# Weights in split transfers on two queues, weights of later stages loaded during the routing, the rows to scatter held in SBUF, and a 26-bit bisection

## The chip, the cores and the metric

The kernel runs on one core of a Trainium2 chip. The metric is the device time of one execution in microseconds (us), first to last instruction of that core and what lies around it. Before the change three runs took 6074.57, 6079.31 and 6082.56 us; their median, 6079.31 us, is the time to beat.

## The reference

The network is a small vision tower over 64 images of 224x224, each 196 tokens of 192 features, all in float32:

```python
h = tok(x)                               # patches 16x16x3 -> 192
h = h + L0_attn(layernorm(h))            # 8 heads, relative position bands, and an MLP
h = h + L0_ffn(layernorm(h))             # routed: 8 experts, 192 -> 768 -> 192
h = h + L1_attn(layernorm(h))            # 12 heads, rotary, causal
h = h + L1_ffn(layernorm(h))             # top-k routed rows, attention, MLP
```

The routed part bears on the change. Each of the 12544 tokens goes to the expert of its largest softmax probability, and each expert takes at most 1960 tokens, those of highest probability:

```python
capacity = int(1.25 * N / E)
probs = softmax(xf @ switch_w + switch_b)
prob_max, routes = probs.max(-1), probs.argmax(-1)
rank = place within the expert by (-prob_max)
keep = rank < capacity
buf[routes, rank] = xf                        # kept rows
o = gelu(buf @ w1 + b1) @ w2 + b2
out = where(keep, o[routes, rank], xf) * prob_max
```

## The kernel before, in words

Five engines run programs of their own, written out by hand, and meet at semaphores: SyncE (SP) issues nearly all transfers, GpSimd (POOL) the indirect ones, ScalarE (ACT) the images' loads. There is no scheduler: the order in the source is the order on the engine. Four stages follow one another, with a barrier of all engines between two:

- Stage A (`stage_a`), image by image in a software pipeline: patches to tokens, the first attention and its MLP. It leaves each image's rows (`h1`, and `xf`, normalised) and router logits in DRAM. At its start SP issues 17 loads of weights by `load_all` (L133 to L137, called at L303). One semaphore counts them all, and PE, ACT, POOL and DVE each wait for the whole count before they do more than set constants (L392 and following, L437, L539). `load_x`, the first image's load, stands behind that wait on ACT.
- Stage B (`stage_b`): routing. `lg` holds all logits as 98x128x8. DVE finds each token's expert and probability, then bisects, for all experts at once, the bit pattern of the lowest probability that still fits: `BITS` = 30 rounds of the loop at L1294 to L1304, each with one small matmul on PE that sums a count over the partitions (L1249 to L1251). Two prefix sums give every token its slot. Then POOL scatters the rows: in 16 rounds it copies four index pairs (L1228), issues eight indirect transfers of 98 rows (L1234), and waits for all eight. Their source is one of four small tiles, `b_xrow0` to `3`, that SP fills from DRAM one image at a time (L1217).
- Stage C (`stage_c`): the experts, in pairs, each with four batches of 512 rows. Per batch: rows in (`c_xs`), eight transposes (`flip`), 12 matmuls of 128x512 up, gelu on ACT, 24 matmuls down, rows out by POOL. SP loads `c_ident` and then, at the first batch of each expert, `w1` (97x1536), `w2` (128x1152) and `b2` ahead of the rows (L1385 to L1389).
- Stage D (`stage_d`), again image by image: the second attention and the last layer. Its start is SP's `load_all` of 23 weights (L1728); all engines wait for them, and behind them on SP stand the loads of slots, gains and `h1` that the first gather on POOL (L1793) and the first rows need.

Many weights have 97 partitions: 96 features and a row that carries the bias. Token tiles have 98.

Of the kernel before, what the change touches and what calls it, by code (L numbers as in the profile page):

```python
# [32 lines left out]
T = 98  # L33
F = 96
# [97 lines left out]

def load_all(sp, pairs, arrived):  # L133

    for tile, dram in pairs:
        sp.dma_start(tile, dram).then_inc(arrived, 16)  # L136
    sp.wait_ge(arrived, 16 * len(pairs))  # L137

def stage_a(nc, dr):  # L140

    with ExitStack() as ctx:
# [66 lines left out]

        weights_in = sem("a_weights_in")  # L210
# [91 lines left out]
        def _(sp):  # L302
            load_all(sp, [(ident[:], dr["ident"]), (basis[:], dr["basis"]), (we[:], dr["we"]), (be[:], dr["be"]),  # L303
                          (wq[:], dr["wq"]), (wk[:], dr["wk"]), (wv[:], dr["wv"]), (wo[:], dr["wo"]),
                          (w1[:], dr["w1"]), (w2[:], dr["w2"]), (b2[:], dr["b2"]), (ws[:], dr["ws"]),
                          (n1[:], dr["n1"]), (n2[:], dr["n2"]), (wq_t[:], dr["wq_t"]), (wpos[:], dr["wpos"]),
                          (vpar[:], dr["vpar"])], weights_in)
# [82 lines left out]
        def _(pool):  # L390
# [3 lines left out]
            pool.wait_ge(weights_in, 16 * 17)  # L394
# [41 lines left out]
        def _(act):  # L436
            act.wait_ge(weights_in, 16 * 17)  # L437
            act.wait_ge(consts_set, 9)
# [90 lines left out]
            for n in range(-1, 6):  # L529
                half(Half(0, n))  # L530
# [7 lines left out]
        def _(pe):  # L538
            pe.wait_ge(weights_in, 16 * 17)  # L539
# [319 lines left out]
        def _(dve):  # L859
# [16 lines left out]
            dve.wait_ge(weights_in, 16 * 17)  # L876
# [261 lines left out]
def stage_b(nc, dr, scattered):  # L1138
# [6 lines left out]
    with ExitStack() as ctx:  # L1145
# [31 lines left out]
        xrow = [sb(f"b_xrow{n}", [T, 2, D]) for n in range(4)]  # L1177
        idx = [sb(f"b_idx{n}", [T, 2], INT32) for n in range(4)]
# [20 lines left out]
        x_in = [sem(f"b_x_in{n}") for n in range(4)]  # L1199
        idx_done = [sem(f"b_idx_done{n}") for n in range(4)]  # L1200
        row_free = [sem(f"b_row_free{n}") for n in range(4)]
        BITS = 30
# [1780 lines left out]
```

## Time and profile before

| | us |
|---|---|
| median of three runs | 6079.31 |
| profiled execution, own time | 6081.32 |
| its span, first to last instruction | 6079.7 |
| stage A | 0 to 2176.8 |
| of this, until the weights of A are in | 0 to 65.99 |
| stage B, routing | 2179.4 to 2375.95 |
| stage B, scatter | 2375.95 to 2596.1 |
| stage C | 2599.0 to 3258.0 |
| of this, until the first matmul-engine instruction | 2599.0 to 2629.06 |
| stage D | 3263.7 to 6079.7 |
| of this, until the first matmul-engine instruction | 3263.7 to 3373.37 |

Busy over the span: PE 5326.6 us (88%), DVE 2975.1 (49%), ACT 1950.6 (32%), POOL 842.0 (14%). The profile's rows of "busy tenths" cut the span in 40 slices of 152 us. A row of the timeline gives the start in us, the duration in us, the engine, the line, the operation, the tiles written and read and the count of merged instructions; in brackets stands the engine's idle time before it and what ended that. "SPq" is SP's issue of a transfer; its duration is that of issuing, so a long one is an issue that was held up. A row of the windows gives the stretch, its length, busy time and count of each engine, the granted clock of TensorE as a share of 2.4 GHz, the mean busy share of 16 DMA engines, and GB/s.

### The profile page before, as it was taken

The page shows a single profiled execution, that of the slowest core. Times are in us where ns is not written, and L with a number is a line of the kernel's source. Part 1 is how long each engine was busy: PE and PEld are TensorE (multiplying, and loading weights), DVE is VectorE, ACT ScalarE, POOL GpSimd, SP SyncE. Part 2 cuts the span into 40 slices and gives each one's busy share as a digit, 9 for nine tenths or more (in the row PEclk, how much of TensorE's full clock was granted, in tenths as well). Part 3 has the DMA queues.
Part 4 walks back from the last instruction along what each step waited for, and adds up shares of the span by engine and source line. Part 5 has one row for each costly group of instructions (what it writes and reads, how often), then busy time and mean ns, then how long its engine had stood idle before and what let it go on. Part 6 is the DMA issues. An engine that isn't in the chain of part 4 may idle for free. (4 is left out here: it accounts for less than half of the span.)

```text
span 6079.7 us, 115432 instructions
## 1 busy us (share of the span) xinstructions
PE 5326.6 (88%) x47102; PEld 4488.7 (74%) x47102; DVE 2975.1 (49%) x9892; ACT 1950.6 (32%) x3270; POOL 842.0 (14%) x999
## 2 busy tenths in 40 slices
PE   4999999999999921069994699999999999999998
PEld 3888888888888820046662588888888888888887
DVE  1454444544454454001110366666666666666665
ACT  1443344343434300011110133333333333333333
POOL 0111111111111102500000111111111111111110
PEclk9999999999999955589997699999999999999998
DMA  3334343344344301211110000000000000000000
GB/s 105 114 110 121 115 120 113 115 120 120 110 118 116 116 8 34 89 62 54 55 56 32 15 13 11 10 12 11 11 11 11 11 10 12 11 10 12 11 11 5
DMA packets 266653, 334.40 MB, mean 55 GB/s; under 512 B 45587, under 2 KB 240812, under 8 KB 266570
## 3 DMA queue, kind: packets, MB, share of 16 engines
q1 hardware_dynamic: 242506, 262.81, 15.0%
q10 hardware_dynamic: 9216, 38.54, 2.0%
q0 software_dynamic: 14848, 31.88, 1.6%
q8 instruction: 60, 0.98, 0.1%
q14 instruction: 23, 0.19, 0.0%
HBM read 176.54 MB, written 156.60 MB: 55 GB/s over the span
## 5 line engine op out<-in xcount | busy, mean ns | idle before, releaser
L1440 PE MATMUL c_ps<-c_xT,c_w 97*128 97x512 f32 x768 | 338.1, 597 | 6.1 <-DVE c_xT L1463 6.1
L1809 POOL TENSOR_TENSOR d_rr<-d_vv,d_half_neg 98x2 f32<-98x2 f32 x64 | 44.5, 696 | 1747.0 <-DVE d_vv L2751 1747.0
L1413 ACT ACTIVATE c_gT<-c_ps 128x512 f32<-128x512 f32 x192 | 114.6, 597 | 528.5 <-PE c_ps L1440 528.5
L1440 PEld LDWEIGHTS c_ps<-c_xT,c_w 97*128 97x128 f32 x768 | 145.8, 191 | 177.5 <-issue 177.5
L581 PE MATMUL a_ps<-a_we,a_xin 128*98 128x192 f32 x1536 | 265.7, 330 | 2.4 <-issue 2.4
L1426 PE MATMUL c_ps<-c_ident,c_xs 128*96 128x128 f32 x256 | 34.1, 277 | 266.5 <-DMA c_xs<-rows 266.5
L1450 PE MATMUL c_ps<-c_w,c_gT 128*128 128x192 f32 x1536 | 258.0, 328 | 3.1 <-ACT c_gT L1413 3.1
L1450 PEld LDWEIGHTS c_ps<-c_w,c_gT 128*128 128x128 f32 x1536 | 248.7, 190 | 10.1 <-issue 6.3
L581 PEld LDWEIGHTS a_ps<-a_we,a_xin 128*98 128x98 f32 x1536 | 246.5, 166 | 3.4 <-issue 3.0
L1426 PEld LDWEIGHTS c_ps<-c_ident,c_xs 128*96 128x96 f32 x256 | 29.6, 128 | 282.8 <-DMA c_xs<-rows 267.5
L492 ACT ACTIVATE a_bT<-a_ps,a_n 96x196 f32<-96x196 f32 x128 | 46.8, 414 | 487.7 <-PE a_ps L557 487.7
L1463 DVE COPY c_xT<-c_ps 96x1024 f32<-96x1024 f32 x32 | 39.1, 1221 | 324.4 <-PE c_ps L1426 324.4
L572 PE MATMUL a_ps<-a_eT,a_wk 97*128 97x196 f32 x1024 | 186.9, 336 | 0.0
L572 PE MATMUL a_ps<-a_eT,a_wq 97*128 97x196 f32 x1024 | 183.5, 333 | 0.0
L572 PEld LDWEIGHTS a_ps<-a_eT,a_wk 97*128 97x128 f32 x1024 | 167.6, 190 | 16.5 <-issue 16.3
L930 DVE COPY a_vx<-a_ps 98x384 f32<-98x384 f32 x64 | 35.7, 558 | 294.5 <-PE a_ps L564 294.5
L572 PEld LDWEIGHTS a_ps<-a_eT,a_wq 97*128 97x128 f32 x1024 | 174.9, 193 | 0.0
L455 ACT ACTIVATE a_band<-a_ps 98x1576 f32<-98x1576 f32 x64 | 95.1, 1486 | 235.1 <-PE a_ps L602 235.1
L1934 ACT ACTIVATE d_aT<-d_ps,d_c,d_g 96x196 f32<-96x196 f32 x128 | 58.4, 505 | 343.1 <-PE d_ps L1994 343.1
L481 ACT ACTIVATE a_pT<-a_ps 98x1568 f32<-98x1568 f32 x64 | 94.5, 1477 | 218.2 <-PE a_ps L749 218.2
L572 PE MATMUL a_ps<-a_bT,a_w 97*128 97x196 f32 x768 | 160.6, 347 | 0.8 <-ACT a_bT L492 0.8
L2757 DVE TENSOR_SCALAR d_xh<-d_hm,d_mv,d_rr 98x192 f32<-98x192 f32 x128 | 135.5, 1098 | 51.9 <-POOL d_rr L1809 51.9
(396 smaller groups left out, 13621.6 us busy)
## 6 DMA issues: line engine op xcount, KB each, us to landing
band_rows<-a_band SPq DMA_DIRECT2D x128, 603.3 KB
a_pos<-band_rows SPq DMA_DIRECT2D x128, 600.2 KB
a_xin<-in_x ACTq DMA_DIRECT2D x64, 588.0 KB, 3.7
rows<-a_zero SPq DMA_DIRECT2D x32, 678.0 KB
c_xs<-rows SPq DMA_DIRECT2D x32, 384.0 KB
rows<-c_yo POOLq DMA_DIRECT2D x32, 384.0 KB, 2.9
h_rows<-a_h SPq DMA_DIRECT2D x64, 147.0 KB
xf_rows<-a_xf SPq DMA_DIRECT2D x64, 147.0 KB
```

What stands on the lines that cost most here:

```text
L455: act.activation(band[im][:, 0:4, :], ps[0:T, 1:5, 0:2 * BAND], ACT.Copy).then_inc(band0_copied, 1)
L481: act.activation(pT1[im][:], ps[0:T, 0:4, 0:2 * SEQ], ACT.Exp, scale=DK0 ** -0.5).then_inc(exped_1, 1)
L492: last = act.activation(bT[im][0:F, k, :], ps[0:F, 7, k * SEQ:(k + 1) * SEQ], ACT.Identity, scale=n2[:, k:k + 1])
L572: last = pe.matmul(ps[:, bank + (m - m0) // 2, at:at + SEQ], w[:, k, m * 128:(m + 1) * 128], src[:, k, :], start=(k == 0), stop=(k == 1))
L581: last = pe.matmul(ps[0:T, 5, c * D:(c + 1) * D], xin[im][:, k, c * T:(c + 1) * T], we[:, k, :], start=(k == 0), stop=(k == 5))
L1413: act.activation(gT[n % 2][:, m, :], ps[:, UP + at % UPS, :], ACT.Gelu).then_inc(gelued, 1)
L1426: last = pe.transpose(ps[0:F, k, s * 128:(s + 1) * 128], xs[n % 2][:, s, k * F:(k + 1) * F], ident[:])
L1440: last = pe.matmul(ps[:, UP + at % UPS, :], w1[e2][:, k, m * 128:(m + 1) * 128], xT[n % 2][:, k, :], start=(k == 0), stop=(k == 1))
L1450: last = pe.matmul(out, gT[n % 2][:, m, s * 128:(s + 1) * 128], w2[e2][:, m, :], start=(m == 0), stop=(m == M - 1))
L1809: pool.tensor_tensor(rr[im][:], vv[im][:], half_neg[:, 0:2], ALU.pow).then_inc(hm_scaled, 1)
L1934: last = act.activation(aT[im][0:F, k, :], ps[0:F, 5, k * SEQ:(k + 1) * SEQ], ACT.Identity, scale=g2[:, k:k + 1], bias=c2[:, k:k + 1])
L2757: last = dve.tensor_scalar(xh[im][:, c, :], hm[im][:, c, :], mv[im][:, c, 0:1], rr[im][:, c:c + 1], ALU.subtract, ALU.mult)
```

## The change

It has five parts.

1. A new function `load` splits a tile's load in two where its partitions are no multiple of 16: the first 96 of 97 or 98 in one transfer, the rest in a second. Stage A's weights go by it, nine tiles on SP and eight on ACT, and ACT issues the first image's load ahead of them, before its wait.
2. Stage D's 23 weight tiles are allocated after stage A and stay until the end (`held`). ACT issues their loads in stage B behind its one exponential (37 transfers), and waits for them there at the end of the stage. Stage D's `load_all` is gone; stage C uses the same identity.
3. The first two experts' `w1`, `w2`, `b2` are loaded by ACT in stage B too (unsplit), and SP's first eight row loads of stage C stand without weight loads before them. The later experts' loads stay on SP where they were.
4. All 64 images' `xf` rows are loaded into one tile `b_xrow` (98x128x192) by eight transfers on SP, issued before the routing is computed. POOL then issues 128 indirect transfers, written out without a loop, with the slot tile itself as index; from the ninth on each waits for the one eight before it.
5. `BITS` is 26 and the bisection starts from `FLOOR` = 0x3C000000 (0.0078) instead of 0. A largest probability of eight is at least 0.125.

```diff
+def load(eng, tile, dram, arrived):
+    whole = tile.shape[0] // 16 * 16
+    eng.dma_start(tile[0:whole], dram[0:whole]).then_inc(arrived, 16)
+    if whole < tile.shape[0]:
+        eng.dma_start(tile[whole:tile.shape[0]], dram[whole:tile.shape[0]]).then_inc(arrived, 16)
...
 # stage_a, sync
-            load_all(sp, [(ident[:], dr["ident"]), (basis[:], dr["basis"]), (we[:], dr["we"]), (be[:], dr["be"]),
...
+            load(sp, wq_t, dr["wq_t"], weights_in)
+            load(sp, wpos, dr["wpos"], weights_in)
...
+            load(sp, b2, dr["b2"], weights_in)
 # stage_a, scalar
-            act.wait_ge(weights_in, 16 * 17)
-            act.wait_ge(consts_set, 9)
...
-            for n in range(-1, 6):
+            load_x(Half(0, -1))
+            load(act, we, dr["we"], weights_in)
...
+            load(act, ws, dr["ws"], weights_in)
+            act.wait_ge(weights_in, W_IN)
+            act.wait_ge(consts_set, 9)
+            for n in range(6):
 # stage_b
-        BITS = 30
+        PARTS = 8
+        BITS = 26
+        FLOOR = 0x3C000000
 # stage_b, sync
+            for n in range(PARTS):
+                at = slice(IMAGES // PARTS * n, IMAGES // PARTS * (n + 1))
+                sp.dma_start(xrow[:].rearrange("p (i c) f -> p i (c f)", c=2)[:, at], dr["xf"].rearrange("i p f -> p i f")[:, at]
+                             ).then_inc(x_in, 16)
             sp.wait_ge(slots_done, 1)
...
-            with sp.Fori(0, IMAGES // 4) as i:
-                for n in range(4):
-                    sp.wait_ge(row_free[n], i + 1)
-                    sp.dma_start(xrow[n][:].rearrange("p c f -> p (c f)"),
-                                 dr["xf"][bass.ds(4 * i + n, 1)].rearrange("a p f -> (a p) f")).then_inc(x_in[n], 16)
 # stage_b, gpsimd
+            pool.wait_ge(x_in, 16 * PARTS)
             pool.wait_ge(slots_done, 1)
-            for n in range(4):
-                pool.sem_inc(row_free[n], 1)
-            with pool.Fori(0, IMAGES // 4) as i:
...
+            for n in range(COLS):
+                if n >= 8:
+                    pool.wait_ge(scattered[n % 8], 16 * (n // 8))
+                pool.sem_inc(fence, 1)
+                pool.indirect_dma_start(out=dr["rows"], out_offset=bass.IndirectOffsetOnAxis(ap=slot[:, n:n + 1], axis=0),
+                                        in_=xrow[:, n, :], in_offset=None).then_inc(scattered[n % 8], 16)
+            for n in range(8):
+                pool.wait_ge(scattered[n], 16 * (COLS // 8))
 # stage_b, scalar
             act.activation(ex[:], ex[:], ACT.Exp).then_inc(exped, 1)
+            for name, tile in held.items():
+                load(act, tile, dr[name], held_in)
+            for e in range(2):
+                act.dma_start(expert[0][e][:], dr["we1"][e]).then_inc(w_in[e], 16)
+                act.dma_start(expert[1][e][:], dr["we2"][e]).then_inc(w_in[e], 16)
+                act.dma_start(expert[2][e][:], dr["be2"][e]).then_inc(w_in[e], 16)
+            act.wait_ge(held_in, 16 * loads(held.values()))
+            for e in range(2):
+                act.wait_ge(w_in[e], 48)
 # stage_c, sync
-            sp.dma_start(ident[:], dr["ident"]).then_inc(loaded, 16)
...
+            for n in range(NB):
+                rows_in(0, n)
+            with sp.Fori(1, E // 2) as i:
 # stage_d, sync
-            load_all(sp, [(tile[:], dr[name]) for tile, name in weights], weights_in)
```

Three places where the order of instructions moves. On SP, in the loads at the program's start (`a_` tiles are stage A's, sizes are partitions x elements); before, the third to the 14th of 17 loads:

```order
L136 DMA a_we<-in_we 128x1152
L136 DMA a_be<-in_be 98x192
L136 DMA a_wq<-in_wq 97x1024
L136 DMA a_wk<-in_wk 97x1024
L136 DMA a_wv<-in_wv 97x384
L136 DMA a_wo<-in_wo 97x384
L136 DMA a_w1<-in_w1 97x768
L136 DMA a_w2<-in_w2 128x576
L136 DMA a_b2<-in_b2 98x192
L136 DMA a_ws<-in_ws 97x16
L136 DMA a_n1<-in_n1 96x2
L136 DMA a_n2<-in_n2 96x2
```

and after, all of SP's:

```order
L136 DMA a_wq_t<-in_wq_t 64x1536
L136 DMA a_wpos<-in_wpos 64x256
L136 DMA a_vpar<-in_vpar 64x8
L136 DMA a_ident<-in_ident 128x128
L136 DMA a_basis<-in_basis 128x788
L136 DMA a_wk<-in_wk 96x1024
L138 DMA a_wk<-in_wk 1x1024
L136 DMA a_w1<-in_w1 96x768
L138 DMA a_w1<-in_w1 1x768
L136 DMA a_w2<-in_w2 128x576
L136 DMA a_b2<-in_b2 96x192
L138 DMA a_b2<-in_b2 2x192
```

Ahead of SP's `a_wqp` transfer stand now nine tiles in 12 transfers; no row has 97 partitions any more. The rest went to ACT.

On SP, from the end of stage B's tables to the first rows of stage C (`slots` and `gains` are stage B's tables in DRAM, `c_` tiles stage C's; rows named ISA and branches are register work); before:

```order
L1376 DMA c_ident<-in_ident 128x128
L1380 UNCONDITIONAL_BRANCH
L1380 ISA
L1385 ISA
L1385 DMA c_w1_0<-in_we1 97x1536
L1386 ISA
L1386 DMA c_w2_0<-in_we2 128x1152
L1387 ISA
L1387 DMA c_b2_0<-in_be2 128x192
L1388 ISA
L1389 ISA
L1389 DMA c_xs_0<-rows 128x768
```

and after:

```order
L1239 DMA b_xrow<-xf_rows 98x8x384 x8
L1242 DMA slots<-b_slot 98x128
L1243 DMA gains<-b_gain 98x128
L1172 UNCONDITIONAL_BRANCH
L1396 UNCONDITIONAL_BRANCH
L1404 DMA c_xs_0<-rows 128x768
L1404 DMA c_xs_1<-rows 128x768
```

Four transfers ahead of the first `c_xs` are gone, and the loads of `b_xrow` stand ahead of the two tables instead of behind them.

On SP, at the entry to stage D; before, the last nine of the 23 weight loads and the first image's own three loads:

```order
L136 DMA d_uo<-in_uo 97x384
L136 DMA d_um<-in_um 97x384
L136 DMA d_w1<-in_u1 97x1536
L136 DMA d_w2<-in_u2 128x1152
L136 DMA d_b2<-in_ub2 98x192
L136 DMA d_g1<-in_g1 96x2
L136 DMA d_c1<-in_c1 96x2
L136 DMA d_g2<-in_g2 96x2
L136 DMA d_c2<-in_c2 96x2
L1742 DMA d_idx_0<-slots 98x2
L1753 DMA d_gain_0<-gains 98x2
L1758 DMA d_h1_0<-h1_rows 98x384
```

and after, from the end of stage C's rows on:

```order
L1409 COMPARE_AND_BRANCH
L1370 UNCONDITIONAL_BRANCH
L1748 UNCONDITIONAL_BRANCH
L1763 DMA d_idx_0<-slots 98x2
L1774 DMA d_gain_0<-gains 98x2
L1779 DMA d_h1_0<-h1_rows 98x384
L1763 DMA d_idx_1<-slots 98x2
L1774 DMA d_gain_1<-gains 98x2
```

All 23 weight loads are gone from here, and the three loads that the first image needs follow the stage's branch.

## Rows read from the trace of the kernel before

**Rows 1.** The page's slices of 152 us: busy tenths, granted clock, DMA share.
```profile
PE   4999999999999921069994699999999999999998
PEclk9999999999999955589997699999999999999998
DMA  3334343344344301211110000000000000000000
```
**Rows 2.** Windows (columns as told above) at the program's start.
```profile
0.00:3.00 3.00, 0.00 (x0) 0.00 (x0) 1.71 (x5) 0.00 (x0) 1.47 (x6) 1.00 0.29 62
3.00:6.00 3.00, 0.00 (x0) 0.00 (x0) 2.60 (x8) 0.00 (x0) 0.00 (x0) 1.00 0.86 315
6.00:60.00 54.00, 0.00 (x0) 0.00 (x0) 0.73 (x5) 0.00 (x0) 0.00 (x0) 1.00 0.09 32
```
**Rows 3.** DMA view, 0 to 66 us: packets, MB, share; an issue's KB, landing.
```profile
q1 hardware_dynamic: 1852, 3.36, 15.9%
a_xin<-in_x ACTq DMA_DIRECT2D x1, 588.0 KB, 3.8
```
**Rows 4.** Timeline of the start.
```profile
8.16 14.85 SPq L136 DMA_DIRECT2D a_wv<-in_wv  x1
65.99 5.33 PE L544 MATMUL a_ps<-a_wpos,a_wq_t 64*96 64x32 f32 x32 [65.99 <-DMA a_vpar<-in_vpar]
```
**Rows 5.** Timeline of the routing: rounds 2 and 30, and its last instruction.
```profile
2206.65 0.17 DVE L1296 CAST b_bit_i<-b_bit_f 98x8 int32<-98x8 f32 x1 [0.41 <-DVE b_bit_f L1303]
2330.79 0.17 DVE L1296 CAST b_bit_i<-b_bit_f 98x8 int32<-98x8 f32 x1 [0.38 <-DVE b_bit_f L1303]
2375.66 0.29 DVE L1335 TENSOR_TENSOR b_slot<-b_slot_f,b_spare 98x128 int32<-98x128 f32 x1
```
**Rows 6.** Windows: the routing, and the first loads of `b_xrow` and scatters.
```profile
2187.00:2376.00 189.00, 28.10 (x78) 16.65 (x78) 139.83 (x245) 1.06 (x1) 0.00 (x0) 0.52 0.00 0
2379.00:2382.00 3.00, 0.00 (x0) 0.00 (x0) 0.00 (x0) 0.00 (x0) 1.16 (x1) 0.50 0.42 141
```
**Rows 7.** Timeline of the scatter: parts of two rounds of eight, the last scatter.
```profile
2382.03 0.96 POOL L1234 DMA_INDIRECT rows<-b_xrow,b_idx  x1 [0.30 <-issue]
2389.59 0.95 POOL L1234 DMA_INDIRECT rows<-b_xrow,b_idx  x1 [0.30 <-issue]
2392.87 0.55 POOL L1228 COPY b_idx<-b_slot 98x2 int32 x4 [2.32 <-DMA rows<-b_xrow,b_idx]
2394.23 0.96 POOL L1234 DMA_INDIRECT rows<-b_xrow,b_idx  x1 [0.81 <-issue]
2595.11 0.95 POOL L1234 DMA_INDIRECT rows<-b_xrow,b_idx  x1 [0.30 <-DMA rows<-b_xrow,b_idx]
```
**Rows 8.** Tile `b_xrow`: time from a scatter's issue to its landing.
```profile
DMA to landing us min/median/max: 2.3/2.3/3.1
```
**Rows 9.** Timeline at the entry to stage C.
```profile
2599.04 0.37 SPq L1376 DMA_DIRECT2D c_ident<-in_ident  x1
2607.89 39.45 SPq L1389 DMA_DIRECT2D c_xs<-rows  x4
2629.06 1.94 PE L1426 MATMUL c_ps<-c_ident,c_xs 128*96 128x128 f32 x8 [266.45 <-DMA c_xs<-rows]
```
**Rows 10.** Timeline at the entry to stage D.
```profile
3269.13 12.74 SPq L136 DMA_DIRECT2D d_wv<-in_dv  x1
3270.77 0.14 DVE L2455 MEMSET d_minus<- 128x98 f32 x1
3365.28 1.04 POOL L1793 DMA_INDIRECT d_yx<-rows,d_idx  x1 [101.47 <-issue]
3373.37 0.86 PE L1994 MATMUL d_ps<-d_ident,d_xe 98*96 98x98 f32 x4 [117.69 <-DVE d_xe L2496]
```
**Rows 11.** Windows: stage D's pipeline as it fills, and the first full stretch.
```profile
3365.00:3400.00 35.00, 18.48 (x146) 14.86 (x150) 9.80 (x26) 4.08 (x5) 9.50 (x10) 0.65 0.13 34
3400.00:3440.00 40.00, 34.21 (x262) 27.88 (x258) 11.81 (x34) 6.82 (x12) 1.75 (x2) 0.62 0.02 5
3440.00:3474.00 34.00, 31.85 (x246) 24.16 (x247) 15.29 (x46) 7.79 (x19) 0.00 (x0) 0.60 0.00 1
```

More of the change, by code:

```diff
@@ L130, in allocators, with loads @@
     return sb, sb2, sem, sem2
+def load(eng, tile, dram, arrived):
[3 more added lines that the diff above has]
+        eng.dma_start(tile[whole:tile.shape[0]], dram[whole:tile.shape[0]]).then_inc(arrived, 16)
+def loads(tiles):
+    return sum(2 if tile.shape[0] % 16 else 1 for tile in tiles)
 def load_all(sp, pairs, arrived):
@@ L1135, in _, with stage_b @@
                 half(Half(0, n))
-def stage_b(nc, dr, scattered):
+def stage_b(nc, dr, scattered, held, held_in, expert, w_in):
     W = E * COLS
@@ L1176, in stage_b @@
         slot = sb("b_slot", [T, COLS], INT32)
-        xrow = [sb(f"b_xrow{n}", [T, 2, D]) for n in range(4)]
-        idx = [sb(f"b_idx{n}", [T, 2], INT32) for n in range(4)]
+        xrow = sb("b_xrow", [T, COLS, D])
         ps = ctx.enter_context(nc.psum_tensor("b_ps", [128, 8, 512], FP32))
@@ L1198, in stage_b @@
         fence = sem("b_fence")
-        x_in = [sem(f"b_x_in{n}") for n in range(4)]
-        idx_done = [sem(f"b_idx_done{n}") for n in range(4)]
-        row_free = [sem(f"b_row_free{n}") for n in range(4)]
-        BITS = 30
+        x_in = sem("b_x_in")
+        PARTS = 8
+        BITS = 26
+        FLOOR = 0x3C000000
         block = ctx.enter_context(nc.Block())
@@ L1277, in _ @@
             dve.memset(flat1[:], 1.0)
-            dve.memset(bound[:], 0)
+            dve.memset(bound[:], FLOOR)
             dve.memset(bit_f[:], float(2 ** (BITS - 1)))
@@ L2828, in _, with last_stage_weights @@
                 half(Half(0, n))
+def last_stage_weights(nc, ctx):
+    KR, CH = K_ROUTED, H1N // 4
+    shapes = {
+        "ident": [128, 128],
+        "rope": [128, SEQ],
+        "twice": [128, 128],
+        "causal": [T, 2, T],
+        "earlier": [T, 2, SEQ],
+        "places": [T, KR],
+        "blocks": [F, 2, 6, KR],
+        "dq": [FB, 2, CH * 128],
+        "dk": [FB, 2, CH * 128],
+        "dv": [FB, 2, D],
+        "dp": [FB, 2, D],
+        "uq": [FB, 2, D],
+        "uk": [FB, 2, D],
+        "uvz": [FB, 2, D + 1],
+        "uo": [FB, 2, D],
+        "um": [FB, 2, D],
+        "u1": [FB, 2, HID],
+        "u2": [128, 6, D],
+        "ub2": [T, D],
+        "g1": [F, 2],
+        "c1": [F, 2],
+        "g2": [F, 2],
+        "c2": [F, 2],
+    }
+    return {name: ctx.enter_context(nc.sbuf_tensor(f"held_{name}", shape, FP32)) for name, shape in shapes.items()}
 def build(nc, dr):
     with ExitStack() as ctx:
-        scattered = [ctx.enter_context(nc.semaphore(f"b_scattered{n}")) for n in range(4)]
+        scattered = [ctx.enter_context(nc.semaphore(f"b_scattered{n}")) for n in range(8)]
         y_out = [ctx.enter_context(nc.semaphore(f"c_y_out{n}")) for n in range(2)]
         gathered = [ctx.enter_context(nc.semaphore(f"d_gathered{n}")) for n in range(2)]
+        held_in = ctx.enter_context(nc.semaphore("held_in"))
+        w_in = [ctx.enter_context(nc.semaphore(f"c_w_in{n}")) for n in range(2)]
         stage_a(nc, dr)
-        stage_b(nc, dr, scattered)
-        stage_c(nc, dr, y_out)
-        stage_d(nc, dr, gathered)
+        held = last_stage_weights(nc, ctx)
+        with ExitStack() as inner:
+            expert = [[inner.enter_context(nc.sbuf_tensor(f"c_{name}_{e}", shape, FP32)) for e in range(2)]
+                      for name, shape in (("w1", [FB, 2, HID]), ("w2", [128, HID // 128, D]), ("b2", [128, D]))]
+            stage_b(nc, dr, scattered, held, held_in, expert, w_in)
+            stage_c(nc, dr, y_out, held["ident"], expert, w_in, held_in, loads(held.values()))
+        stage_d(nc, dr, gathered, held, held_in)
 def dram_views(nc, given):
```

111 lines of the change are left out of this document (49 added, 62 removed).

## The prediction, made before the change was run

> **What bounds the kernel now.** I read the page's slices first. TensorE is busy nine tenths or more of nearly every slice, but for slices 15 to 18 and slices 22 and 23, and the first has only four tenths [rows 1]. The loops of stages A, C and D are bound by TensorE, and the change does not touch them; what it touches is the joints. So I read next, by windows, timeline and DMA view, what ends the wait at each joint, and looked for work that would be late next.
>
> At the start no compute engine but for constants works before 65.99 us, when the last weight's landing releases PE [rows 4]. The windows say why: 315 GB/s at a DMA share of 0.86 between 3 and 6 us, then 32 GB/s at 0.09 for 54 us [rows 2]. 
> **Stage A's weights.** The weights are 3.36 MB [rows 3], and the first image's 588 KB now comes in front of them: 0.60 MB, 3.96 in all. Up to 6 us the rows give 3 x 62 + 3 x 315 GB/s = 1.13 MB [rows 2]. The other 2.83 MB at 315 GB/s take 9.0 us, to 15.0; 0.5 us for the tail of small transfers gives 15.5. SP issues 12 transfers and ACT 14 at about 0.4 us each (0.37 for c_ident) [rows 9], so issuing, some 6 us, is not later. From there on the order of dependent work (the weights' products, the zeroing of pads, embedding) is the same, so it all moves: 65.99 - 15.5 = **50.5 us**. Ends: at 141 GB/s, the rate of the stretch in rows 6 with its first latency in it, the 2.83 MB end at 26 and the gain is 40; at a share of 1.0 (315 / 0.86 = 366 GB/s) they end at 13.7 and it is 52.
>
> Does a split really spread the rows? The 98-row loads of b_xrow ran at a share of 0.42 over 3 us with the wait for the first byte in it [rows 6], the 97-row ones at about one engine's. 
> **Stage B, routing.** Rounds 2 to 30 start from 2206.65 to 2330.79: 28 periods, 4.434 us each [rows 5]. Four fewer: **17.7 us**. Each round waits on the one before, so nothing hides any of it, and the starting value costs one constant. During the routing DMA now works where its share was 0.00 [rows 6]: 9.6 MB of rows, 3.5 MB of stage D's weights and 2.5 MB of two experts (sizes from the tiles' shapes), 15.6 MB. At 141 GB/s these take 111 us; the two 97-row tiles w1 of 0.6 MB each go at the 32 GB/s of rows 2 beside them, 37 us. The routing leaves 2375.95 - 2187 - 17.7 = 171 us. So POOL's new wait for the rows and ACT's for the weights are over before the slots are there, by 60 us or more. If the cover were gone, each further us of transfer would be one us of delay; behind POOL's wait stand only the scatters, behind ACT's only the barrier, 161 us later still. What the traffic does to DVE's rounds no row shows; stage A's loop runs under a DMA share of 0.3 to 0.4 [rows 1] with TensorE still nine tenths busy, so I take 0, with ends -0 and +5 us.
>
> **Stage B, scatter.** From the last slot at 2375.95 [rows 5] to the last scatter's end at 2596.06 are 220.1 us [rows 7], 128 scatters. Within a round they follow each other at 0.96 + 0.30 = 1.26 us (2389.59 - 2382.03 over six steps); a round's joint costs more, since POOL waits for all landings (2.32 us), copies indices (0.55) and waits again (0.81) [rows 7]. The change leaves the 1.26: 128 x 1.26 = 161.3, and 1.0 us for the first start, 162.3. The new wait, for the transfer eight before, looks back 10.1 us, and a landing takes 2.3 to 3.1 us [rows 8], so it holds nothing. Gain **57.8 us**. Whether a wait and an increment ahead of every scatter lengthen the gap is not quite settled: of two scatters of one pair (L1231 to L1236) the first already stands behind waits and an increment, and the six steps, three of each kind, are 1.26 on average [rows 7]. Ends: 0 and, if each pays the 0.81 of a round's first scatter in place of 0.30, +65.
>
> **Entry to stage C.** SP began at 2599.04, could issue the first rows at 2607.89 and PE could start at 2629.06, released by the rows, which queued behind a 97-row w1 [rows 9]. Now they are SP's first issue. It lands in about 3.3 us (588 KB took 3.8 us, a scatter of 75 KB took 2.3 [rows 3, 8]; these are 384 KB), so PE starts at 2602.8 in old time: **26.3 us**. Weights and identity are there from stage B. Next would be DVE's two constants of 1024 elements on one partition, which I put below these 4 us. Ends: 24 and 27.
>
> **Entry to stage D.** POOL's first gather was issued at 3365.28 and PE's first transpose came at 3373.37, both behind 23 loads, most at a single engine's pace (d_wv's issue alone took 12.74 us) [rows 10]. With the weights there, what is next is DVE's constants, which end at 3270.91 [rows 10], and behind them two casts of some 0.6 us; SP's own three small loads, issued from 3263.7, are in by then. So the gather is issued at 3271.6 instead of 3365.28: **93.7 us**. Ends: 91 and 95.
>
> Then the pipeline fills, and here the clock matters. Between 3365 and 3474 TensorE was granted 0.65, 0.62 and 0.60 of full speed, the level of 1.2 GHz most of the time, while it was busy 18.5, 34.2 and 31.9 us [rows 11]. TensorE's idle time before shrinks from 118 to 24 us [rows 10]. I expect the fill to start from half speed all the same, as wherever TensorE waited in slices 15 to 17 [rows 1]: 0. Were it high throughout, busy time would fall by 18.5 x 0.35 + 34.2 x 0.38 + 31.9 x 0.40 = 32 us; low throughout, it would rise from 84.5 to (12.0 + 21.2 + 19.1) x 2 = 104.6, by 20. The fills of A and C can shift in the same way by less.
>
> **The sum.** 50.5 + 17.7 + 57.8 + 26.3 + 93.7 = 246.0 us. Against the profiled execution, 6081.32 us, which is 1.6 us above its span and 2.0 above the median, 5835.3; against the median of the runs, 6079.31 - 246.0 = **5833.3 us**. Its own range: stage A -2 to +11, scatter up to +10, clock -20 to +15, the rest +5: 5812 to 5855.
>
> **Rivals.**
> 1. The scatters pay the longer gap. For it: the new instruction stream has wait and increment before each. Against it: the even 0.30 [rows 7]. Half of the +65 gives 5866, all of it 5898.
> 2. Splitting does not spread the rows of 96. Then stage A's 50.5 us stay where they are, while B, C and D keep their gains, since their loads lie beside 171 us of routing: 5884 us. Against it: rows 6 and the 97-row pace in rows 2. This is also the way in which the change would not do what it says.
> 3. The clock comes out otherwise in the fill of D: 5801 if high throughout, 5853 if low.
> 4. Slower than before: the scatters run one at a time, each held until the one before has landed, because the wait for the eighth before acts as a wait for the latest. A step is then 0.96 + 0.30 + 2.3 = 3.56 us, 128 make 456 instead of 161, and 5833 becomes 6128. It decides from a step of 1.26 + 246 / 128 = 3.2 us on. Against it: 2.3 us of landing against 10.1 us of distance [rows 7, 8].
>
> **How the numbers follow.** The forecast has 0.76, rival 1 0.09, rival 2 0.04, rival 3 0.08 (0.05 high, 0.03 low), rival 4 0.02, no change to speak of 0.01. About 0.2% (12 us) is what a measurement of this kernel can tell from no change. All cases but the last two are faster by far more: faster 0.97, within 0.2% 0.01, slower 0.02. The range reaches from the high clock, 5798, to where half of rival 1 ends, 5872; outside lie rival 2, the rest of rival 1 and rival 4.
>
> **What would show it.** Right: PE's first matmul at 15 to 17 us; the routing's rounds still 4.43 us and 26 of them; scatters at an even 1.26 us, about 162 us from the last slot; SP's first c_xs issue at the head of stage C and PE 4 us after it; the gather 8 us after stage D's start; per-image time in A and D unchanged. Wrong: a low plateau of GB/s in the first 60 us; a gap over 0.3 us between scatters; a wait of POOL on b_xrow after the slots are done; rounds longer than 4.43 us under the traffic; a fill of stage D that is 10 us longer or shorter than 109.

## The result, and the profile after

The changed kernel takes 5840.23 us (median of four runs, 5838.39 to 5841.5); the kernel before took 6077.33 us beside it (four runs, 6074.57 to 6082.56). The ratio is 0.9609, 95% interval 0.9594 to 0.9624: 237.1 us less. The profiled execution took 5841.5 us with a span of 5839.9, so the spans of the two profiles differ by 239.8 us.

The page's slices of after, each now 146 us, in the first line of [rows 1] (busy tenths of TensorE), and the DMA queue that brings instructions (packets, MB, share of 16 engines):

```profile
PE   7999999999999951099997999999999999999998
q8 instruction: 60, 0.98, 0.1%
```

The first slice went from 4 to 7, the hole of stages B and C's entry from four slices to three, and the second hole, at stage D's entry, from two slices (4 and 6 of [rows 1]) to one with 7. Everything else in this line reads as before: the loops were not touched. The instruction queue, q8, will matter in one of the experiments.

Now the joints one by one. Windows at the start (columns as in [rows 2]):

```profile
0.00:3.00 3.00, 0.00 (x0) 0.00 (x0) 1.70 (x5) 0.00 (x0) 1.47 (x6) 1.00 0.40 93
3.00:6.00 3.00, 0.00 (x0) 0.00 (x0) 2.60 (x8) 0.00 (x0) 0.00 (x0) 1.00 1.07 260
6.00:12.00 6.00, 0.00 (x0) 0.00 (x0) 0.73 (x5) 0.00 (x0) 0.00 (x0) 1.00 1.02 257
12.00:17.00 5.00, 0.00 (x0) 0.00 (x0) 0.00 (x0) 0.00 (x0) 0.00 (x0) 1.00 1.03 253
17.00:20.00 3.00, 0.00 (x0) 0.00 (x0) 0.00 (x0) 0.00 (x0) 0.00 (x0) 1.00 0.12 35
```

The plateau of 32 GB/s over 54 us [rows 2] is gone. Between 3 and 17 us all 16 engines are busy (share 1.02 to 1.07), but they move 253 to 260 GB/s, not the 315 at a share of 0.86 that the sum was built on. The last three microseconds carry only 0.10 MB. The timeline of after, at the five places that stood in [rows 4, 5, 7, 9, 10] (start, duration, engine, line, operation; in brackets the idle time before and who ended it):

```profile
20.01 5.33 PE L571 MATMUL a_ps<-a_wpos,a_wq_t 64*96 64x32 f32 x32 [20.01 <-DMA a_ws<-in_ws]
28.57 6.29 PE L608 MATMUL a_ps<-a_we,a_xin 128*98 128x192 f32 x24 [2.29 <-issue]
...
2161.83 0.17 DVE L1323 CAST b_bit_i<-b_bit_f 98x8 int32<-98x8 f32 x1 [0.41 <-DVE b_bit_f L1330]
2263.80 0.17 DVE L1323 CAST b_bit_i<-b_bit_f 98x8 int32<-98x8 f32 x1 [0.38 <-DVE b_bit_f L1330]
2313.19 0.29 DVE L1362 TENSOR_TENSOR b_slot<-b_slot_f,b_spare 98x128 int32<-98x128 f32 x1
...
2314.57 1.17 POOL L1254 DMA_INDIRECT rows<-b_xrow,b_slot  x1 [186.91 <-issue]
2324.86 0.96 POOL L1254 DMA_INDIRECT rows<-b_xrow,b_slot  x1 [0.30 <-DMA rows<-b_xrow,b_slot]
2474.80 0.96 POOL L1254 DMA_INDIRECT rows<-b_xrow,b_slot  x1 [0.30 <-DMA rows<-b_xrow,b_slot]
...
2479.13 5.45 SPq L1404 DMA_DIRECT2D c_xs<-rows  x3
2482.28 1.94 PE L1453 MATMUL c_ps<-held_ident,c_xs 128*96 128x128 f32 x8 [182.15 <-DMA c_xs<-rows]
...
3118.08 0.35 SPq L1763 DMA_DIRECT2D d_idx<-slots  x1
3125.26 0.25 DVE L2479 CAST d_causal_b<-held_causal 98x196 bf16<-98x196 f32 x1
3126.50 1.04 POOL L1814 DMA_INDIRECT d_yx<-rows,d_idx  x1 [8.31 <-DVE d_causal_b L2479]
3134.46 0.86 PE L2015 MATMUL d_ps<-held_ident,d_xe 98*96 98x98 f32 x4 [24.36 <-DVE d_xe L2517]
```

PE's first matmul stands at 20.01 us instead of 65.99, and the first image's at 28.57. The two rounds shown are 23 apart, 101.97 / 23 = 4.43 us each, as before, and there are 26. The scatters run from 2314.57 to 2475.76, 161.2 us, with a gap of 0.30 us before each, the ninth (2324.86) included: the wait for the eighth before never holds. PE starts 3.2 us after SP's first issue of stage C (30.0 before), and the gather is issued 8.4 us after stage D's first issue, released by DVE's cast, as predicted. The ledger of the two traces, from one stage's first issue to the next:

| part | before, us | after, us | gain | predicted |
|---|---|---|---|---|
| start to stage B's first load | 2179.4 | 2134.3 | 45.0 | 50.5 |
| from there to the slots being there (routing) | 196.7 | 179.2 | 17.5 | 17.7 |
| slots to stage C's first issue (scatter) | 223.0 | 165.6 | 57.4 | 57.8 |
| stage C | 664.7 | 639.0 | 25.7 | 26.3 |
| stage D | 2816.0 | 2721.8 | 94.2 | 93.7 |
| sum | | | 239.8 | 246.0 |

Windows of after: three of the routing, in which the rows, the resident weights and two experts arrive; two in the middle of stage C; three of stage D's fill, as in [rows 11]; two more of the fill, counted from TensorE's first transpose; and one of stage D's loop:

```profile
2142.00:2170.00 28.00, 1.49 (x6) 1.21 (x6) 23.27 (x30) 1.06 (x1) 0.00 (x0) 0.50 0.96 248
2200.00:2240.00 40.00, 4.51 (x18) 3.66 (x18) 29.68 (x64) 0.00 (x0) 0.00 (x0) 0.50 0.21 67
2250.00:2313.00 63.00, 15.77 (x28) 6.59 (x28) 43.60 (x60) 0.00 (x0) 0.00 (x0) 0.55 0.00 0
2801.00:2803.00 2.00, 2.00 (x4) 0.71 (x3) 0.00 (x0) 0.60 (x1) 0.00 (x0) 0.55 0.19 80
2803.00:2805.00 2.00, 2.00 (x4) 0.86 (x3) 0.00 (x0) 0.11 (x1) 0.00 (x0) 0.60 0.00 0
3119.40:3154.30 34.90, 14.93 (x100) 12.75 (x100) 12.79 (x42) 2.93 (x4) 8.53 (x9) 0.65 0.12 31
3154.30:3194.30 40.00, 31.38 (x259) 24.52 (x258) 12.73 (x32) 6.39 (x9) 2.02 (x2) 0.63 0.02 5
3194.30:3228.30 34.00, 31.90 (x267) 24.81 (x265) 15.00 (x50) 8.20 (x19) 0.70 (x1) 0.55 0.02 5
3134.40:3149.20 14.80, 12.08 (x62) 10.50 (x62) 1.79 (x3) 2.93 (x4) 1.51 (x2) 0.73 0.04 10
3134.40:3169.40 35.00, 24.66 (x188) 19.54 (x192) 8.98 (x20) 5.72 (x7) 4.25 (x5) 0.65 0.05 13
3500.00:3800.00 300.00, 292.21 (x3064) 255.65 (x3064) 200.06 (x587) 114.65 (x238) 44.91 (x49) 1.00 0.04 11
```

The first round of the pair above (2161.83) starts inside the window with a share of 0.96, and its period is that of the quiet ones. In D's fill the clock reads 0.65, 0.63 and 0.55, against 0.65, 0.62 and 0.60 [rows 11]: the clock term was near zero, as taken.

### The profile page after: what moved, and what is told of

Its sections match the earlier page's. It is cut to its first block and busy times, and to the rows that moved or that the text cites. A ratio compares the mean times of both kernels' runs of the same rounds, so it can differ in the third digit from the quotient of the medians.

```text
span 5839.9 us, 114881 instructions
## 1 busy us (share of the span) xinstructions
PE 5325.2 (91%) x47094; PEld 4486.1 (77%) x47094; DVE 2960.5 (51%) x9864; ACT 1952.3 (33%) x3270; POOL 833.3 (14%) x935
## 5 line engine op out<-in xcount | busy, mean ns | idle before, releaser
L1453 PE MATMUL c_ps<-held_ident,c_xs 128*96 128x128 f32 x256 | 34.1, 277 | 182.2 <-DMA c_xs<-rows 182.2
L1453 PEld LDWEIGHTS c_ps<-held_ident,c_xs 128*96 128x96 f32 x256 | 29.7, 128 | 198.5 <-DMA c_xs<-rows 183.2
L1955 ACT ACTIVATE d_aT<-d_ps,held_c,held_g 96x196 f32<-96x196 f32 x128 | 58.5, 506 | 343.1 <-PE d_ps L2015 343.1
L1502 DVE TENSOR_TENSOR c_yo<-c_ps,c_b 128x768 f32<-128x768 f32 x32 | 30.6, 958 | 261.5 <-PE c_ps L1477 261.5
```

What stands on the lines that cost most here:

```text
L1453: last = pe.transpose(ps[0:F, k, s * 128:(s + 1) * 128], xs[n % 2][:, s, k * F:(k + 1) * F], ident[:])
```

## The experiments

Three questions were open: which edit brings what, since several of them hide behind each other; why stage A gained 46 and not 50.5; and whether the cheap waits are as cheap as argued. Unless another kernel is named, an experiment is the changed kernel with one edit.

**Splitting alone, in the kernel before.** All on SP's queue, nothing resident, routing and scatter untouched:

```diff
-        sp.dma_start(tile, dram).then_inc(arrived, 16)
+        whole = tile.shape[0] // 16 * 16
+        sp.dma_start(tile[0:whole], dram[0:whole]).then_inc(arrived, 16)
...
+        if whole < tile.shape[0]:
+            sp.dma_start(tile[whole:tile.shape[0]], dram[whole:tile.shape[0]]).then_inc(arrived, 16)
...      (and in stage C every expert's w1 likewise, as 96 rows and 1)
```

> The kernel before with one edit: every load of load_all and each expert's w1 is issued as a transfer of the rows up to the last multiple of 16 and one of the rest; all stays on SP, nothing is resident, 30 bits, old scatter. Theory (transfers of 97 rows run on one engine, and that was the wait at three joints): the weights of A are in at about 20 us instead of 66 (-46); stage C's first transpose comes 10 us after SP's first issue instead of 30 (-20); stage D's 3.5 MB need some 15 to 18 us of issue and transfer instead of 99, so the first transpose comes 28 us after the entry instead of 110 (-82). Sum -148: 5930 us. Rival (it is residency and the second queue that pay, a split changes little): within 20 us of 6077.

Measured: 5927.98 us, ratio 0.9756 (0.9728 to 0.9785), 149 us less than before. The timeline of this kernel at its three entries, and a window of its start:

```profile
16.78 3.40 PE L550 MATMUL a_ps<-a_wpos,a_wq_t 64*96 64x32 f32 x20 [16.78 <-DMA a_vpar<-in_vpar]
...
2548.03 0.36 SPq L1382 DMA_DIRECT2D c_ident<-in_ident  x1
2556.21 1.09 PE L1433 MATMUL c_ps<-c_ident,c_xs 128*96 128x128 f32 x4 [243.31 <-DMA c_xs<-rows]
...
3192.04 0.34 SPq L138 DMA_DIRECT2D d_ident<-in_ident  x1
3213.14 1.04 POOL L1800 DMA_INDIRECT d_yx<-rows,d_idx  x1 [20.99 <-issue]
3221.11 0.86 PE L2001 MATMUL d_ps<-d_ident,d_xe 98*96 98x98 f32 x4 [37.10 <-DVE d_xe L2503]
...
3.00:6.00 3.00, 0.00 (x0) 0.00 (x0) 2.60 (x8) 0.00 (x0) 0.00 (x0) 1.00 1.08 339
```

The start gains 49.2 us, stage C's entry goes from 30.0 to 8.2 us and stage D's from 109.7 (the matmul at 3373.37 [rows 10] after SP's first issue at 3263.7) to 29.1. So of stage C's 26 us splitting brings 22, and of stage D's 94 it brings 81; residency adds 5 and 13. At the start the rest of the change takes 3.2 us back: with the split alone the first matmul comes at 16.78 us, in the changed kernel at 20.01. Cutting off the row that does not fit carries 149 of the 237 us.

**Stage A's weights on one queue.** ACT's loads of weights move to SP behind its own; the first image stays on ACT.

```diff
-            load(act, we, dr["we"], weights_in)
+            load(sp, we, dr["we"], weights_in)
             ... (so for all eight of ACT's)
```

> The changed kernel, but stage A's weights all on SP; only the first image's load stays on ACT. Theory (the 16 engines are full, so the bytes set the end): TensorE's first matmul at 20 us plus or minus 2, as with two queues (20.01), total 5840. If two queues interleaving cost rate (the trace of the changed kernel shows 222 to 260 GB/s at a full share, against 315 on one queue before), it comes at 16 to 17, total 5836. Rival (issuing bounds, so the second queue is what helps): 25 issues of 0.4 us and a held-up ring, 25 us or later.

Measured: 5838.83 us. First matmul at 18.42 us, 1.6 earlier than with two queues. Its window from 6 to 12 us:

```profile
6.00:12.00 6.00, 0.00 (x0) 0.00 (x0) 0.73 (x5) 0.00 (x0) 0.00 (x0) 1.00 1.04 283
```

One queue fills all 16 engines, and moves 283 GB/s at a share of 1.04 where two move 257 at 1.02. The second queue bought nothing; the total is 1.4 us less, which these runs can hardly tell from none.

**Stage A's weights whole, on two queues.**

```diff
-            load(sp, wk, dr["wk"], weights_in)
+            sp.dma_start(wk[:], dr["wk"]).then_inc(weights_in, 16)
             ... (so for all 17)
```

> The changed kernel, but stage A's 17 weights unsplit, on the same two queues. Theory (a 97-row transfer runs on one engine, and both queues' go to the same one, as the Trainium skill has it in DMA: Bandwidth & Descriptors, Why a DMA increments its semaphore by 16 and not by 1: on the hardware queues the lowest-numbered ones): 1.4 MB through one engine at some 25 to 27 GB/s, first matmul at 60 to 66 us, total 5883. If the queues use different engines: SP's wk and w1 (0.68 MB) and ACT's wq, wv, wo, ws (0.69 MB) run side by side, first matmul at about 32, total 5852. Rival (the second queue made the gain, not the split): first matmul at 20, total 5840.

Measured: 5883.06 us. The timeline and the windows of this kernel:

```profile
18.00:60.00 42.00, 0.00 (x0) 0.00 (x0) 0.00 (x0) 0.00 (x0) 0.00 (x0) 1.00 0.09 34
66.57 3.72 PE L571 MATMUL a_ps<-a_wpos,a_wq_t 64*96 64x32 f32 x22 [66.57 <-DMA a_ws<-in_ws]
```

Two queues and no split: the plateau is back, 34 GB/s at a share of 0.09, as in [rows 2] (one engine of 16 would be 0.06), and the first matmul stands where it stood before. Both queues' 97-row transfers go one after the other at the pace of about one engine. The Trainium skill (DMA: Bandwidth & Descriptors, section "Why a DMA increments its semaphore by 16 and not by 1") deals a transfer to the largest number of engines, at most 16, that divides its slowest dimension, and on the hardware queues to the lowest-numbered ones; that is one engine for 97 rows, the same for both queues. The plateau agrees. By that rule and this plateau a queue more does not help while the row count has no divisor up to 16. The time is also that of rival 2, 5884.

**30 rounds of bisection.**

```diff
-BITS = 26
+BITS = 30
```

> The changed kernel with BITS = 30 and the same starting value. Theory: four rounds of 4.43 us more, 5840 + 17.7 = 5858. Rival (the rounds run beside something that ends later, or cost differently under the new traffic): less than 10 us.

Measured: 5857.75 us, 17.5 more than with 26: four rounds of 4.4 us. Nothing hides a round.

**The scatters wait in rounds of eight.**

```diff
-                if n >= 8:
-                    pool.wait_ge(scattered[n % 8], 16 * (n // 8))
+                if n and n % 8 == 0:
+                    for q in range(8):
+                        pool.wait_ge(scattered[q], 16 * (n // 8))
```

> The changed kernel, but POOL waits before every eighth scatter for all of the eight before, as in the kernel before; the rows stay in SBUF and no index is copied. This divides the 57 us that the scatter gained. Theory: each of 15 joints waits out a landing of 2.3 us less the 0.3 of an ordinary gap, and some 0.3 more for eight waits: 2.3 x 15 = 35 us, total 5875; the other 22 us were the index copies (0.55 + 0.51 us x 16) and the first load. Rival (the rows' loads from DRAM held the scatter, so their residency made the gain, and the joints cost nothing): within 5 us of 5840.

Measured: 5869.29 us. The first joint in the timeline (the second reads 2.34 too):

```profile
2326.17 0.96 POOL L1255 DMA_INDIRECT rows<-b_xrow,b_slot  x1 [2.34 <-DMA rows<-b_xrow,b_slot]
```

Fifteen joints at 2.34 instead of 0.30 us are 30.6 us; the time shows 29.1, 6 less than expected. So of the 57.4 us that the scatter gained, the distance of the wait is worth about half. For the other half the rows of before show the parts, but no run takes them apart: at 15 joints a copy of indices (0.55) and the longer gap behind it (0.81 for 0.30) [rows 7], 16 us; the first scatter issued 1.1 us after the last slot instruction's end (2313.48 to 2314.57) and no longer 4.6 (2375.95 to 2380.56), 3.5 us; and in the kernel before the waits at the joints were longer than 2.34, 38.4 us in all 15, which is 3.3 us. Some 5 us stay open.

**The scatters one at a time.** This tests rival 4's price and its break-even point.

```diff
-                if n >= 8:
-                    pool.wait_ge(scattered[n % 8], 16 * (n // 8))
+                if n:
+                    pool.wait_ge(scattered[(n - 1) % 8], 16 * ((n - 1) // 8 + 1))
```

> The changed kernel, but each scatter waits for the one directly before it. It measures what rival 4 of the prediction priced. Theory: a step is 0.96 + 0.30 + 2.3 = 3.56 us instead of 1.26, 127 steps make +292 us, total 6132, slower than the kernel before. If part of the landing time runs beside POOL's 0.96, the step is 2.6 to 3.3 us and the total 6010 to 6100.

Measured: 6086.86 us, ratio 1.0012 (1.0001 to 1.0022): 247 us over the changed kernel, no faster than before.

Two of its scatters in the timeline:

```profile
2320.89 0.96 POOL L1254 DMA_INDIRECT rows<-b_xrow,b_slot  x1 [2.22 <-DMA rows<-b_xrow,b_slot]
2324.06 0.96 POOL L1254 DMA_INDIRECT rows<-b_xrow,b_slot  x1 [2.21 <-DMA rows<-b_xrow,b_slot]
```

A step is 3.17 us, 0.96 and a wait of 2.21, not the 3.56 of the prediction and of the expectation's first theory: the 0.30 of an ordinary gap does not come on top of a landing. The time lies where the expectation put it for that case, between 6010 and 6100. The point from which rival 4 decides, 3.2 us, is confirmed by a kernel that stands close to it: 127 steps that are 1.91 us longer are 243 us, and the time shows 247, the whole gain.

**TensorE kept busy at stage D's entry.** 32 large matmuls with overwritten results, to see which clock the fill starts from.

```diff
             pe.wait_ge(weights_in, W_IN)
+            for _ in range(32):
+                pe.matmul(ps[:, 0, 0:2 * D], ident[:], w2[:, 0:2, :].rearrange("p m f -> p (m f)"), start=True, stop=True)
             pe.wait_ge(consts_set, CONSTS)
```

> The changed kernel, and at stage D's entry TensorE runs 32 matmuls of 128x384 on weights into a bank that nobody reads, in the 16 us in which it otherwise waits for its first rows; the output is not changed by them. Theory A (the fill of stage D runs at the low clock because TensorE was idle before): the clock is high when the rows come, the first stretch of 35 us no longer shows 0.65, and up to 12 us go: 5828. Theory B (the clock in the fill follows the gaps inside the fill): the first matmuls run fast, then the grant falls as before, total 5836 to 5842. If the 32 matmuls at half speed (0.65 us each, 21 us) outlast the wait, up to 5 us are lost: 5845.

Measured: 5964.51 us, 124 more than the changed kernel, which neither theory had. Two windows of the fill, counted from the first transpose, and one of the loop, then the waits (engine, line, who was waited for: us in total, times, longest) and the instruction queue of this kernel:

```profile
3139.50:3154.30 14.80, 10.64 (x85) 8.83 (x87) 4.84 (x12) 2.93 (x4) 0.51 (x1) 0.91 0.02 5
3139.50:3174.50 35.00, 25.48 (x235) 19.38 (x234) 9.41 (x21) 5.72 (x7) 2.74 (x3) 0.67 0.04 10
3500.00:3800.00 300.00, 283.99 (x2881) 248.02 (x2880) 190.10 (x560) 108.97 (x223) 44.48 (x49) 0.98 0.05 12
```
```profile
PE d_ps L2375 <- issue: 55.4, 27, 2.4
...
q8 instruction: 304, 4.98, 0.4%
```

The question on the clock has its answer. With the engine busy up to the first transpose, the granted clock in the 14.8 us from there is 0.91 instead of 0.73, but over 35 us it is 0.67 against 0.65: what the fill gets at its start it has lost again soon after, with TensorE busy for 25 of the 35 us in both. That is theory B, and a busy entry brings nothing here. It costs something: the first transpose comes 22.8 us after the stage's first issue (3116.76) instead of 16.4. The other 118 us do not come from there. They come from the loop: 27 times TensorE stands still for 2.1 us at the same line, waiting for nothing that the profile names, and the instruction queue moved 304 packets where the changed kernel moved 60. This asked for experiments of their own.

**The same shift with light work, and a shift of one packet.** A float32 matmul shows here as two weight loads and two matmuls (the 32 appear as 64 and 64), so they put 128 instructions in front of the loop. A packet of q8 is 4.98 MB / 304 = 16.4 KB. The first kernel adds 32 small matmuls alone, 128 instructions; the second the 32 large and 32 small, 256.

```diff
+            for _ in range(32):
+                pe.matmul(ps[:, 0, 0:32], ident[:], w2[:, 0, 0:32], start=True, stop=True)
```

> After with only 32 matmuls of 128x32 on TensorE at stage D's entry, some 5 us of light work that ends before the engine is needed, and the same shift of the code as the 32 large ones gave (128 instructions). Theory 1 (the place of the loop's code): 304 packets of instructions, a stall of 2.2 us in each round, 5955 to 5960 us. Theory 2 (the large matmuls themselves, or the clock they leave): no stalls, 60 packets, 5840 us.

> After with 32 matmuls of 128x384 and 32 of 128x32 on TensorE at stage D's entry (results overwritten). The kernel with the 32 large ones alone took 5964.5 us: a stall of 2.2 us once in each round of stage D's loop, and 304 packets instead of 60 on the queue that brings instructions. A fp32 matmul shows as two weight loads and two matmuls, so those 32 shifted the loop's code by 128 instructions, and a packet there is 16.4 KB. Theory 1 (where the loop's code lies against blocks of a packet's size decides; 64 matmuls shift it by 256 instructions, one such block): stalls gone, 60 or 61 packets, 5845 to 5850 us. Theory 2 (the matmuls themselves or the state they leave the engine in): 5965 us or more, 304 packets.

Measured: 5955.92 us (5953.21 to 5964.25) with the 128 and 5858.41 (5856.39 to 5859.53) with the 256. The kernel with 128 has 304 packets on the instruction queue, as the 32 large ones had. Its waits, a window of its loop, one such stall in its timeline and the window behind it:

```profile
PE d_ps L2375 <- issue: 56.1, 27, 2.4
...
3500.00:3800.00 300.00, 283.95 (x2866) 248.16 (x2859) 187.50 (x551) 105.76 (x217) 44.26 (x48) 0.97 0.05 12
3445.99 1.34 PE L2375 MATMUL d_ps<-d_aT,held_u 97*128 97x196 f32 x3 [2.21 <-issue]
3446.00:3452.00 6.00, 6.00 (x18) 6.00 (x19) 1.44 (x3) 1.02 (x2) 0.83 (x1) 0.50 0.02 5
```

Of the kernel with 256, its instruction queue and where its first transpose stands:

```profile
q8 instruction: 61, 1.00, 0.1%
3149.32 0.87 PE L2019 MATMUL d_ps<-held_ident,d_xe 98*96 98x98 f32 x4
```

Light work costs nearly as much as heavy (116 of 124 us, and 6 of the rest are the heavy work's later first transpose), and twice the instructions cost almost nothing in the loop: its stalls are gone with its packets. Of the 18 us that are left, 15 are the later entry (the transpose comes 31.6 us after the stage's first issue, 3117.76, instead of 16.4), more than expected because the small ones took 8.3 us after the large; the other 3 are not traced. So the place of the loop's code decides: 128 instructions further on it pays, 256 further on, one packet, it does not. The loop branches back 27 times, and 244 further packets are 9 per round: in every round of the kernel with 128 the code of the loop is brought anew, in the changed kernel it is not.

The Trainium skill (Runtime: NRT & Kernel Launch, section "Instruction fetch mechanics") says that TensorE's instruction memory holds 2048 instructions, that it is refilled in blocks of 256, and that a taken branch to a target outside the current window of two such blocks forces a fetch. The block of 256 agrees with the packets of 16.4 KB and with the shift that heals. The window of two does not: the changed kernel's round has over 1670 recorded matmuls and weight loads (3064 of each in 300 us, at 82 us per round), more than six blocks, and branches back without a fetch; here the measurement decides. That the loop touches eight blocks in one place and nine in the other, one more than the memory of 2048 holds, would explain the 9 packets, but no run counts the loop's instructions, so this last step is argued and not shown.

Per round the loss is about 116 / 27 = 4.3 us, and the stall is 2.1 of it. The rest goes with the clock: right behind the stall shown it is 0.50, the lower level, for 6 us in which TensorE is busy throughout. The mean is 0.97 to 0.98 in the loop of the two kernels with stalls and 1.00 in the others, which over a round of 82 us is about 2 us.

**The first gather of stage D does not wait for DVE's constants.**

```diff
-            pool.memset(half_neg[:], -0.5).then_inc(consts_set, 1)
+            pool.memset(half_neg[:], -0.5).then_inc(half_set, 1)
             pool.wait_ge(weights_in, W_IN)
-            pool.wait_ge(consts_set, CONSTS)
+            pool.wait_ge(half_set, 1)
```

> The changed kernel, but POOL's first gathers of stage D no longer wait for DVE's constants, only for its own. Theory (DVE's constants are what ends last at this joint now; the slots are in about 2.5 us after SP's issue): the first gather is issued at 2.8 us after the entry instead of 8.4 and the first transpose comes some 5 us sooner, 5835. The rest of DVE's constants is then last. Rival (the gather's own input is late too): 0 to 2 us.

Measured: 5834.88 us, 5.3 less. The first transpose, at 3134.46 in the changed kernel, in this kernel's timeline:

```profile
3127.88 0.86 PE L2016 MATMUL d_ps<-held_ident,d_xe 98*96 98x98 f32 x4 [19.54 <-DVE d_xe L2518]
```

TensorE's wait fell from 24.36 to 19.54 us. DVE's constants were what came next at this entry, as the prediction had named them.

**The first products on the first constants.**

```diff
-            load(sp, wq_t, dr["wq_t"], weights_in)
+            load(sp, wq_t, dr["wq_t"], first_in)
             ... (so for wpos and vpar; TensorE waits for the rest behind the products)
```

> After, but the three small constants that the first products of stage A need (the position table and its two partners) add to a semaphore of their own, so TensorE forms these products while the other weights still land. After's first matmul stood at 20.01 us and the products and their copies took some 8 us. Theory (the start is a chain weights, then products, then images): first matmul near 8 us, the first image's matmuls as soon as the weights are in, 5832 us, 8 less than after. Rival (the start is set by something else, input rows or VectorE's constants): 5840, no change.

Measured: 5831.56 us, 8.7 less than the changed kernel.

Its timeline at the first products and at the first image's matmuls:

```profile
9.86 5.32 PE L570 MATMUL a_ps<-a_wpos,a_wq_t 64*96 64x32 f32 x32 [9.86 <-DMA a_vpar<-in_vpar]
19.60 5.86 PE L609 MATMUL a_ps<-a_we,a_xin 128*98 128x192 f32 x24 [3.47 <-DMA a_wqp<-a_vw]
```

The products hide behind the arrival of the other weights. The first image's matmuls start at 19.60 us, 9.0 earlier than in the changed kernel (28.57), and wait for the small transfer of a_wqp that follows the products.

**All three together**: one queue, early gather, early products.

> After with the three edits that looked good apart: stage A's weights on one queue (-1.6 in its own run), the first gather of stage D not waiting for VectorE's constants (-5), and the first products on the three constants of their own (-8 if that works). Theory (they lie at separate places and add): 5825 us. Rival (TensorE's code is shifted by the edits and its last loop pays for it as with the 32 extra matmuls): 5940 or more.

Measured: 5827.55 us (5823.05 to 5830.86), ratio to before 0.9583 (0.9567 to 0.9599). The edits apart sum to 1.4 + 5.3 + 8.7 = 15.4 us; together they bring 12.7. The first image's matmuls stand at 19.88 us, no earlier than with two queues, because a_wqp's small transfer, not the weights, is what ends the wait: the queue's 1.4 us has nothing left to shorten. (That transfer was issued at 15.45 us and landed 4.4 us later; with two queues it was issued at 16.60 and took 3.0. It now shares its queue with all the weights, which would explain the difference but was not tried.) The rest is within what the runs can tell. This version is the fastest of the study, 254 us or 4.2% under the 6081.08 us that the kernel before took beside it; its instruction queue shows 60 packets.

## Why the prediction was right, and where it was not

- **Stage A, 50.5 us predicted, 46.0 measured at PE's first matmul, 45.0 at the stage's end: the term that was mis-sized.** The mechanism held: splitting alone brings 49.2, two queues without it nothing, so rival 2, in which a split does not spread the rows, is out. The bytes were right: 3 x 93 + 3 x 260 + 6 x 257 + 5 x 253 + 3 x 35 GB/s are 3.97 MB up to 20 us, where 3.96 were reckoned. The two times made of them were not. The full rate lasted until 17.0 us and not 15.0, because I carried 315 GB/s at a share of 0.86 over from three microseconds [rows 2], while after's windows are at 1.02 to 1.07 with 253 to 260 GB/s. And the tail took 3.0 us, not 0.5. A share near 1 says that engines are occupied, not at which rate: the kernel with the split alone moved 339 GB/s at 1.08 between 3 and 6 us, the changed one 260 at 1.07. Why the rate falls stays open: the average packet is 0.94 MB / 353 = 2.7 KB in those three microseconds of before, 1.54 MB / 930 = 1.7 KB in after's 6 to 12 us, but after's packets of 4.4 KB between 3 and 6 us ran at 260 GB/s too. No experiment varied the size alone. Part of the work in front was also not needed there: from PE's first matmul to the first image's stand 8.6 us before (65.99 to 74.61), with the split alone (16.78 to 25.40) and after, so the first image's 0.60 MB, which those two load only behind the weights, had been hidden. Ahead of the weights they cost, at 260 GB/s, an estimated 2.3 of the 3.2 us that the changed kernel is behind the split alone; no run moved this load by itself.
- **Routing, 17.7 predicted, 17.5 measured.** Rounds of 4.43 us before and after and under the traffic, and +17.5 for the four put back. The arrival was over as reckoned: nothing moves from 2250 us on, 63 us before the slots, where 60 or more were predicted. The price of 0 for DVE under traffic was right.
- **Scatter, 57.8 predicted, 57.4 measured.** The gap of 0.30 stays even with a wait ahead of each, which settles rival 1. The experiment with the joint put back, expected at 5875, gave 5869, near enough to show which wait was gone.
- **Stage C's entry, 26.3 against 25.7.** PE came 3.2 us after the issue, predicted 3.8. The rest is in the stage: between 2801 and 2805 us the granted clock was 0.55 and 0.60 with TensorE fully busy, which costs 2 x 0.45 + 2 x 0.40 = 1.7 us; at that point of the stage before it was 1.00 (2946 to 2958 us). What made it fall is not traced.
- **Stage D's entry, 93.7 against 94.2.** DVE's constants were next, as named: the early gather took 4.8 us off that wait. The fill's clock came out as before.
- **Rival 4's price, 3.56 us per step, was wrong: 3.17 measured**, since 0.30 was added to a landing that already covers it. With the right one this rival's sum gives 5833 + 128 x 1.91 = 6078, not 6128, and the kernel that does it took 6087. Its break-even of 3.2 us holds.

The total, 5833.3 against 5840.2, is off by 7 us, in the two profiles by 6.2: stage A's 5.5, and less than 1 us in each other part.

## What to carry to other kernels

A slot to wait for should lie several landings back, since waiting for the latest one, 3.17 us per step against 1.26, cost as much as the whole change had brought. When a harmless edit to one engine's program costs 2% all through a loop, read the instruction queue's packets before anything else.

## What the runs showed of the hardware that I had not expected

- 128 instructions of TensorE ahead of a loop made it 116 us slower (5956 against 5840 us); 256 did not. The signs are a stall of 2.1 us per round with "issue" as its cause, at the same line each time, and 304 instead of 60 packets of 16.4 KB on the instruction queue.
- Behind a stall of 2.1 us in a loop that is otherwise full the granted clock was 0.50 for 6 us (3446 to 3452), the loop's mean was 0.97 to 0.98 instead of 1.00, and the loss was about twice the stall's length (4.3 us per round).
- Two hardware queues side by side moved no more than one for the same loads: 257 GB/s at a share of 1.02, against 283 at 1.04.
- Keeping TensorE busy up to a pipeline's fill raised the granted clock of the fill's first 14.8 us from 0.73 to 0.91, but over 35 us it was 0.67 against 0.65.
